# Retention: diagonal absolute sums from GpSimd's positive parts, and three quarters of the off-diagonal absolute values on ScalarE

### What does this kernel compute?

```python
qk = jnp.einsum('bhqd,bhkd->bhqk', qr, kr) * mask[None]      # mask: causal, decaying
denom = jnp.clip(jnp.sum(jnp.abs(qk), axis=-1, keepdims=True), 1.0, 50000.0)
out = jnp.einsum('bhqk,bhkd->bhqd', qk / denom, vr)
...
out = out * jax.lax.rsqrt(jnp.mean(out * out, axis=-1, keepdims=True) + EPS)
return jax.nn.silu(g) * out.reshape(bsz, tgt_len, E)
```

### What was edited?

GpSimd computes 2 max(m, 0) of the masked diagonal m in place of ScalarE's |m|. The values' extra column holds minus the weights instead of 0, so that near_sums gives the sum of 2 max(m, 0) - m = |m|. Of the off-diagonal absolute values VectorE keeps n = 3, 7, 11, ...; ScalarE takes the others. GpSimd's instructions are woven by two new lists, and the lists of the other engines have new numbers.

```diff
 ORDER = {
...
+    ("pool", 3, 0): (0, 0, 0, 0, 0, 0, 0, 1, 0, 0, 0, 1),
+    ("pool", 3, 1): (0, 0, 0, 0, 0, 3),
 }
...
+        OFF_ON_DVE = range(3, 2 * H, 4)
...
-                pe.wait_ge(absd_ready, 4 * j + 4)
+                pe.wait_ge(positive_ready, 4 * j + 4)
...
-                    if n % 2:
+                    if n in OFF_ON_DVE:
                         t = full(("of", j, g))
...
-                    ready(("dg", j, g))
-                    if n >= 8:
-                        used_diagonals(act, n // 4 - 2)
-                    a.activation(big[:, 8 + n % 8], big[:, n % 8], ACT.Abs).then_inc(absd_ready, 1)
-                    if n % 2 == 0:
+                    if n not in OFF_ON_DVE:
                         t = full(("of", j, g))
...
-                link(p.memset(vhead[:, b, 0:NC, :, HD], 0.0))
+            def values_copy(b):
+                weights = par_of("d_one").rearrange("p (c j) -> p c j", c=NC)[:, :, HD:H * (HD + 1):HD + 1]
+                link(p.tensor_scalar(vhead[:, b, 0:NC, :, HD], weights, -1.0, None, ALU.mult))
                 t = tiles[("v", 3, b)]
                 pool.wait_ge(t.drained, t.nth)
                 p.tensor_copy(vhead[:, b, 0:NC, :, 0:HD],
                               vtok[:, b].rearrange("p c (h d) -> p c h d", h=H)).then_inc(vpad_ready, 1)
...
+            def positive(b):
+
+                for n in range(H * b, H * b + H):
+                    j, g = n // G, n % G
+                    t = tiles[("dg", j, g)]
+                    pool.wait_ge(t.drained, t.nth)
+                    if n >= 8:
+                        used_diagonals(pool, n // 4 - 2)
+                    p.tensor_scalar(big[:, 8 + n % 8], big[:, n % 8], 0.0, 2.0, ALU.max, ALU.mult).then_inc(positive_ready, 1)
+                    yield
+
+            def opening(b):
+                norm(3, b)
+                if b == 0:
+                    pool.wait_ge(par_in[5], 16)
+                yield
+                values_copy(b)
+                yield
+
+            def gating(b):
                 pool.wait_ge(rms_ready, b + 1)
...
                 norm(4, b)
+                yield
                 biased(4, b)
+                yield
+
+            for _ in opening(0):
+                pass
+            for b in range(B):
+                side = opening(1) if b == 0 else gating(0)
+                merge(ORDER["pool", 3, b], positive(b), side)
+                for _ in side:
+                    pass
+            for _ in gating(1):
+                pass
```

More of the change, by code:

```diff
@@ L90 @@
     ("pe", "rise"): (
[7 rows of a table removed]
[7 rows of a table added]
     ("pe", 4, 1): (
[3 rows of a table removed]
[3 rows of a table added]
     ("dve", "rise"): (
[3 rows of a table removed]
[L106 to L109, removed]
[3 rows of a table added]
+    ("dve", 2, 1): (4, 0, 0, 2, 2, 2, 2, 0, 0, 1, 0, 1, 1, 1, 0, 1, 1, 3),
+    ("dve", 3, 0): (1, 0, 0, 0, 0, 0, 2, 1, 0, 4, 2, 0, 1, 5),
+    ("dve", 3, 1): (0, 0, 0, 0, 3, 2, 0, 2, 4, 0, 7, 2, 0, 2, 2, 2),
+    ("dve", 4, 0): (0, 0, 0, 3, 1, 0, 3, 0, 1, 1, 1, 0, 0, 0, 3, 0, 3, 1, 0, 0, 0, 1),
     ("dve", 4, 1): (
-        0, 0, 0, 0, 0, 0, 0, 0, 0, 0, 0, 0, 0, 1, 1, 1, 0, 1, 1, 0, 0, 0, 0, 0, 2, 0, 0, 0, 0, 0, 0, 0, 2,
-        1, 0, 0, 0, 0, 1, 0, 3),
-    ("dve", "close"): (0, 0, 4, 0, 1, 2, 2, 0, 2, 1, 1, 0, 0, 0, 1),
+        0, 0, 0, 0, 0, 0, 0, 0, 0, 0, 0, 0, 0, 1, 1, 1, 1, 0, 1, 0, 1, 1, 0, 0, 1, 0, 0, 0, 0, 0, 0, 1, 0,
+        1, 0, 0, 0, 1, 1, 0, 2),
+    ("dve", "close"): (0, 0, 1, 3, 0, 3, 0, 0, 0, 3, 0, 0, 1, 0, 3),
     ("act", "rise"): (
[3 rows of a table removed]
[L118 to L121, removed]
-    ("act", 4, 1): (
-        0, 0, 0, 0, 0, 0, 0, 0, 0, 0, 1, 0, 0, 1, 0, 1, 1, 0, 0, 1, 0, 2, 0, 1, 0, 0, 0, 0, 1, 0, 0, 0, 0,
-        0, 0, 0, 0, 0, 0, 3, 1),
-    ("act", "close"): (1, 0, 0, 4, 0, 4, 0, 0, 2, 1, 0, 0, 0, 0, 0, 0, 1),
[3 rows of a table added]
+    ("act", 2, 1): (0, 0, 6, 0, 0, 0, 0, 1, 0, 1, 1, 1, 0, 0, 1),
+    ("act", 3, 0): (1, 1, 0, 0, 0, 2, 1, 0, 2, 2, 1, 0, 3, 1, 2),
+    ("act", 3, 1): (2, 1, 0, 0, 1, 3, 0, 1, 1, 7, 0, 0, 5),
+    ("act", 4, 0): (0, 0, 0, 0, 1, 6, 0, 0, 1, 0, 0, 1, 2, 1, 1, 1, 0, 2, 0, 2),
+    ("act", 4, 1): (
+        0, 0, 0, 0, 0, 0, 0, 0, 0, 1, 0, 0, 0, 0, 0, 3, 0, 0, 2, 0, 0, 0, 0, 0, 1, 0, 0, 0, 0, 0, 1, 1, 0,
+        0, 1, 1, 0, 1, 0, 0, 1),
+    ("act", "close"): (0, 3, 0, 0, 0, 0, 0, 0, 6, 1, 0, 0, 0, 0, 1),
+    ("pool", 3, 0): (0, 0, 0, 0, 0, 0, 0, 1, 0, 0, 0, 1),
+    ("pool", 3, 1): (0, 0, 0, 0, 0, 3),
 }
@@ L286, in decoder @@
         vpad_ready = sem("vpad_ready")
-        absd_ready = sem("absd_ready")
+        positive_ready = sem("positive_ready")
         off_used = sem("off_used")
@@ L1704, in _ @@
                 norm(2, b)
-            for b in range(B):
-                norm(3, b)
-                link(p.memset(vhead[:, b, 0:NC, :, HD], 0.0))
+            def values_copy(b):
+                weights = par_of("d_one").rearrange("p (c j) -> p c j", c=NC)[:, :, HD:H * (HD + 1):HD + 1]
+                link(p.tensor_scalar(vhead[:, b, 0:NC, :, HD], weights, -1.0, None, ALU.mult))
                 t = tiles[("v", 3, b)]
```

### What did one profiled run look like?

One profiled execution on the slowest core, in us unless ns is written; L12 is line 12 of the kernel. 1 busy time (PEld: TensorE's weight loads), 2 busy tenths in 40 slices (PEclk: granted clock), 3 DMA queues, 4 the chain that ended last, 5 costly groups with the idle time before them and its releaser, 6 DMA issues.

```text
span 449.6 us, 7342 instructions
## 1 busy us (share of the span) xinstructions
PE 386.7 (86%) x2796; PEld 207.8 (46%) x2796; DVE 287.1 (64%) x684; ACT 237.6 (53%) x360; POOL 42.0 (9%) x51
## 2 busy tenths in 40 slices
PE   2958878698999899979987888779999999999666
PEld 2544634343678567856664345323323233422335
DVE  4442644663247655497569477898689999815745
ACT  2513463347332425274855642656675666698745
POOL 4921002100001100010002000110000000100020
PEclk9995996869999999999998999999999999999969
DMA  7800000000000000120100000000000000000001
GB/s 241 339 0 16 2 0 0 0 1 0 2 1 0 14 1 1 45 87 2 37 15 2 15 23 15 0 1 2 23 1 12 13 1 1 0 1 1 2 0 47
DMA packets 9127, 10.85 MB, mean 24 GB/s; under 512 B 3819, under 2 KB 8069, under 8 KB 8709
## 3 DMA queue, kind: packets, MB, share of 16 engines
q1 hardware_dynamic: 9093, 10.39, 7.1%
HBM read 7.45 MB, written 0.52 MB: 18 GB/s over the span
## 4 chain that ended last, share of the span: by engine, by line
PE 66%; DVE 17%; ACT 9%; issue 4%; DMA 1%; POOL 1%; SPq 0%; DVEq 0%; ACTq 0%; POOLq 0%
PE one L558 7%; PE one L786 6%; PE pair L539 6%; DVE Mn L1026 5%; PE one L457 4%; PE one L530 4%; PE pair L800 3%; PE one L800 3%; PE one L462 2%; PE one L856 2%; PE one L473 2%; PE one L528 2%; PE one L452 2%; PE pair L462 2%; PE pair L601 2%
## 5 line engine op out<-in xcount | busy, mean ns | idle before, releaser
L1436 ACT ACTIVATE big<-pair 128x1024 f32<-128x1024 f32 (+1 forms) x80 | 79.4, 1023 | 35.6 <-PE pair L539 35.0
L1026 DVE TENSOR_REDUCE Mn<-one 128x1 f32<-128x512 f32 x128 | 80.6, 681 | 11.5 <-PE one L530 11.3
L530 PE MATMUL one<-kw,qst 128*128 128x512 f16 x128 | 42.7, 383 | 7.4 <-DVE Mn L1026 6.5
L558 PE MATMUL one<-big,vst 128*32 128x512 f32 (+1 forms) x320 | 42.6, 605 | 1.4 <-ACT PT L1419 1.3
L539 PE MATMUL pair<-qst,kw 128*128 128x512 f16 x128 | 37.5, 380 | 0.7 <-DVE qst L1038 0.6
L786 PEld LDWEIGHTS one<-params,big 128*128 128x128 f32 x256 | 30.8, 192 | 3.6 <-issue 2.9
L1634 ACT ACTIVATE big<-big 128x512 f32<-128x512 f32 x32 | 19.9, 630 | 22.3 <-DVE big L1318 22.3
L786 PE MATMUL one<-params,big 128*128 128x128 f32 x256 | 31.0, 275 | 0.0
L1675 POOL TENSOR_SCALAR veps<-mv 128x4 f32<-128x4 f32 x12 | 3.2, 263 | 271.2 <-DVE mv L979 271.2
L530 PEld LDWEIGHTS one<-kw,qst 128*128 128x128 f16 x128 | 12.3, 97 | 34.9 <-DVE Mn L1026 21.1
L1318 DVE TENSOR_TENSOR big<-one,params 128x512 f32<-128x512 f32 x32 | 21.5, 683 | 10.4 <-PE one L839 10.1
(11 more groups left out here) (296 smaller groups left out, 771.1 us busy)
## 6 DMA issues: line engine op xcount, KB each, us to landing
kw<-kst SPq DMA_DIRECT2D x64, 32.0 KB, 1.9
params<-par_dram SPq DMA_DIRECT2D x1, 1408.0 KB, 13.8
params<-par_dram SPq DMA_DIRECT2D x1, 1116.0 KB, 9.2
params<-par_dram SPq DMA_DIRECT2D x1, 1024.0 KB, 11.0
params<-par_dram SPq DMA_DIRECT2D x1, 904.0 KB, 4.6
halves<-half_dram SPq DMA_DIRECT2D x1, 800.0 KB, 7.8
params<-par_dram SPq DMA_DIRECT2D x1, 526.0 KB, 14.4
X<-x_dram SPq DMA_DIRECT2D x2, 256.0 KB, 3.0
```

The costliest lines, as they stand in the source:

```text
L530: pe.matmul(t.ap, q, kw[:, j % KR, g], start=True, stop=True).then_inc(t.filled, 1)
L558: mm = pe.matmul(t.ap[32 * g:32 * g + 32], window(vst[0:nk, b, k], 4 * g + s), big[0:nk, 2 * buf + g % 2], start=first, stop=last)
L1026: v.tensor_reduce(dst, src, AX.X, ALU.max).then_inc(t.drained, 1)
L1436: a.activation(big[0:nk, 2 * buf:2 * buf + 2], t.wide[0:nk], ACT.Exp, scale=SCALE).then_inc(t.drained, 1)
```

### What were the times without the change?

| | before |
|---|---|
| median of 3 runs | 450.32 us (448.19 to 452.16) |
| profiled execution, its own time | 451.48 us |
| its span | 449.6 us |
| busy: PE / DVE / ACT / POOL | 386.7 / 287.1 / 237.6 / 42.0 us |
| chain that ended last, by engine | PE 66%, DVE 17%, ACT 9%, issue 4% |
| granted TensorE clock, mean | 0.958 |

### What was expected?

It took retention as bound by TensorE with stretches of VectorE between. A 2.5 us gain, with half a microsecond allowed back, was stated as 2.1 us off 450.3 us: 448.2 us, range 444 to 452.5 us.

### Did it help?

Run time went up by 1.0%.

The changed kernel takes 453.3 us (median of 16 runs, 451.6 to 455.33) against 450.37 us for the kernel before (16 runs, 445.33 to 456.06). The ratio is 1.0101, with a 95% interval of 1.0072 to 1.0131: slower by 1%, some 4.5 us. The profiled execution took 452.05 us, its span is 450.3 us.

The account below looks back on a forecast made before the run.

Parts of the forecast that it names:

- the size of GpSimd's operation: Retention layer: each of GpSimd's 32 positive parts of 128x512 takes between 0.61 and 1.27 us, 20 to 41 us in all.
- most of this is off the path: Retention heads: GpSimd's 20 to 41 us is mostly hidden, being consumed only once the next group of four heads is under way.
- The strongest way to the other side: Retention: GpSimd's positive parts delay the first batch row's normalisation and near sums, some 2 us at three or four places: 456 us.
- four pieces on the chain that ended last: Retention: four of VectorE's sixteen off-diagonal absolute values set the end, 3.6 us together; about two thirds, 2.5 us, gained.
- ScalarE's relief: Retention: ScalarE loses 32 absolute values of 0.63 us and gains 8 off-diagonal ones of 0.80: 20 us less, 6.4 more.
- the busiest engine of the stretch: Retention layer, about 190 to 280 us: TensorE is busiest, 9 to 12 us of each 12 us window.
- The terms 2.5 and 0.5 us: Retention: 2.5 us gained from VectorE's chain pieces; half a microsecond given back by ScalarE serving three of four off-diagonal tiles.

### Why was the prediction wrong?

- **Outcome.** It forecast 448.2 us, faster by 2.1 us, in a range of 444 to 452.5 us. It came out 1.0% slower, 453.3 us, outside the range.
- **The main cause** is the length of GpSimd's positive part at the start of the retention heads. It takes 1.92 us, and seven of them, 13.24 us in a row, stand ahead of the normalisation that opens the block for the second batch row. That began 8.2 us after its input was ready, against 0.09 us before; VectorE idled 8.9 us, TensorE waited 1.5 us for the positive parts that its first near sums read and 3.3 us for the normalised rows, and its granted clock fell to 0.70 and 0.66. From VectorE's first product of a head's diagonal with the triangle to its first work on the second row's projections took 19.7 us instead of 13.2. With a 0.61 us copy in the place of the positive part, in the same order, that took 12.1 us and the kernel 446.4 us, a ratio of 0.9931 to the kernel before instead of 1.0101.
- **The step that failed: the size of GpSimd's operation.** The prediction bounded the positive part by two neighbours, a copy (0.61 us) and a product of two tensors (1.27 us). Both are the wrong kind. The maximum with 0 alone took 1.49 us (the kernel 450.9 us, a ratio of 1.0058), the maximum and the doubling 1.92 us, so that the 20 to 41 us of work that were forecast for GpSimd became 60.8 us. No row of the trace before had this operation at this size; the only nearby one, an addition on 128x4 at 0.26 us, shows what a small one costs and not what 512 elements add. The sum should have been made with an unknown above 1.27 us.
- The Trainium skill, GPSIMD Engine Reference, section 3.1, counts at best about 1.8 cycles for each element, 769 ns for 512 elements, and section 4.1 calls one-input work "roughly line-rate". By the 769 ns the seven would take 5.4 us, an estimate; the trace has 13.24 us, and the measurement decides. GpSimd's copy, at 613 ns, is within that price.
- **The step "most of this is off the path".** It held from the second group of heads on: from there to the residual sum of the first row 0.61 us and 1.92 us positive parts differ by 0.2 us in 39. It failed at the start, where there is no group ahead to hide behind: TensorE has made the scores of six heads in under 5 us (185.12 to 189.67 us), and soon after has little left that does not wait for GpSimd. The two steps failed together: at the forecast's own 1.27 us seven positive parts from 186.39 us on would have ended at about 195.3 us, an estimate, 3.8 us after the input of the normalisation at 191.50 us.
- **The strongest way to the other side** was named rightly in kind, with 456 us: GpSimd keeps its order, so normalisations stand behind positive parts. But it was placed at the first row's normalisation, in the middle, and at 1.27 us each; there GpSimd waited 2.54 us for its input and held nothing. It struck at the second row's, at the start. Moving that one step forward in GpSimd's list gave 451.5 us, a ratio of 1.0019; taking the first four positive parts off GpSimd gave 450.2 us and 1.0030; both together 448.5 us and 0.9981.
- **What was right.** VectorE's off-diagonal absolute values had four pieces on the chain that ended last, 3.6 us, of which about two thirds were to go; two of the four went, 1.9 us. With the copies the kernel gained 3.1 us by the ratio, where 2.1 us was forecast for positive parts of between 0.61 and 1.27 us. That run also holds ScalarE's relief and the new lists, so how much of its gain is VectorE's is not shown.
- **Smaller slips.** TensorE was called the busiest engine of the stretch; it is over the whole, but in three of the seven windows of the table of before VectorE was busier (10.24 against 9.99 us, 9.95 against 9.47, 11.09 against 9.56). The terms 2.5 and 0.5 us give 2.0 us, not 2.1. Neither changes the outcome.
- **The clock** made the pause dearer: in the changed kernel the granted clock fell to the lower of its two levels (1.2 against 2.4 GHz) after TensorE's waits, and was there for most of the first near sums and the first projections; eight matmuls of the near sums took 0.66 us instead of 0.43 us. The Trainium skill, TensorE: Matmul & The Clock Gate, section "Why this matters for your kernels", advises against idle gaps of TensorE between bursts of matmuls; the trace agrees, with 0.70 and 0.66 after the waits, where the kernel with copies kept 1.00. How much of the 6.5 us that the start of the heads lost (19.7 less 13.2) is the clock was not measured by itself.
- **Left open.** Whether the new lists of the units after the heads' start gain or lose by themselves was not tried. The new lists ahead of the heads, put alone into the kernel before, gave a ratio of 0.9988, with an interval that holds 1; a gain of up to some 2 us there is not ruled out.

### What carries over to other kernels?

Before work moves to an engine that was idle, find the price of that very operation at that size, or count it as unknown above its dearest neighbour; here 1.92 us stood against a copy of 0.61 us. An idle engine is often the one that does the small links on which everybody waits, so look at what stands behind the moved work in its order, first of all at the start of a stage, where no earlier work hides a wait. A few of the moved pieces decide: here the first seven of 32, while in the 39 us that follow the start the length of the others made 0.2 us of difference.

### What did the runs show of the hardware?

- GpSimd on 128x512 f32, SBUF to SBUF: copy 613 ns, one operation with a scalar (maximum) 1485 ns, two operations (maximum, product) 1918 ns (1910 to 1928 over 32), a product of two tensors 1272 ns. Here the one with a scalar is dearer than the product of two tensors, and the second operation adds 0.43 us.
- With GpSimd busy for 61 us more, the triangle products of VectorE kept their length, 683 ns before and 684 ns after on average: no contention that these rows show.
